# Projections in another order, the first combination moved into the second attention's block, and the tail's orders changed

**Profiler page.** How to read it: one execution, slowest core, us unless ns; L and a number is a source line. 1 busy time by engine, 2 the same in 40 slices (tenths; PEclk the granted TensorE clock), 3 DMA queues, 4 the chain that set the end, 5 groups by cost and what they waited for, 6 DMA issues and landing times. The chain is left out here.

```text
span 1519.4 us, 23160 instructions
## 1 busy us (share of the span) xinstructions
PE 1401.9 (92%) x7248; PEld 923.4 (61%) x7248; DVE 783.0 (52%) x2194; ACT 656.5 (43%) x1444; POOL 547.2 (36%) x717
## 2 busy tenths in 40 slices
PE   6769999989996999998699999999999989999897
PEld 4446666667655777775344445444444857667786
DVE  6857777757711333322377677677555475311111
ACT  2436666653331223232356666666666022331121
POOL 1067878741770000004446547544443001221111
PEclk9979999999997999999699999999999999999999
DMA  6787554504565888976622212201100612101440
GB/s 202 226 246 196 158 192 156 180 10 146 215 249 177 283 281 283 284 240 201 230 72 84 68 58 77 77 28 47 38 29 1 168 56 91 41 32 55 155 156 23
DMA packets 176502, 209.31 MB, mean 138 GB/s; under 512 B 25285, under 2 KB 149993, under 8 KB 176400
## 3 DMA queue, kind: packets, MB, share of 16 engines
q1 hardware_dynamic: 141328, 153.93, 32.2%
q10 hardware_dynamic: 26624, 33.56, 6.1%
q0 software_dynamic: 8448, 20.55, 4.2%
HBM read 125.57 MB, written 84.97 MB: 139 GB/s over the span
## 5 line engine op out<-in xcount | busy, mean ns | idle before, releaser
L1188 POOL TENSOR_SCALAR a_prob<-a_prob,a_recip 128x512 f32<-128x512 f32 x256 | 174.1, 692 | 209.4 <-DVE a_recip L1312 208.9
L1356 ACT ACTIVATE a_prob<-a_ps_s,a_nmax 128x512 f32<-128x512 f32 x256 | 174.1, 686 | 88.3 <-DVE a_nmax L1307 80.4
L496 ACT ACTIVATE a_pT<-a_ps_t 128x512 f32<-128x512 f32 x256 | 150.3, 601 | 100.8 <-PE a_ps_t L436 91.5
L1307 DVE TENSOR_REDUCE a_nmax<-a_ps_s 128x1 f32<-128x512 f32 x256 | 163.6, 680 | 58.3 <-PE a_ps_s L1225 58.2
L416 POOL TENSOR_SCALAR a_low<-a_low,a_nmax 128x512 f32<-128x512 f32 x256 | 173.2, 693 | 56.6 <-DVE a_nmax L473 56.6
L1234 PEld LDWEIGHTS a_ps_t<-c_ident,a_prob 128*128 128x128 f32 x1024 | 111.0, 142 | 103.8 <-issue 62.1
L436 PE MATMUL a_ps_t<-c_ident,a_low 128*128 128x128 f32 x1024 | 155.1, 274 | 1.6 <-POOL a_low L416 1.6
L1234 PE MATMUL a_ps_t<-c_ident,a_prob 128*128 128x128 f32 x1024 | 142.1, 282 | 3.7 <-POOL a_prob L1188 3.2
L436 PEld LDWEIGHTS a_ps_t<-c_ident,a_low 128*128 128x128 f32 x1024 | 128.9, 142 | 25.6 <-POOL a_low L416 4.1
L982 DVE COPY e_xT<-e_ps_x 128x512 f32<-128x512 f32 x64 | 44.2, 691 | 184.9 <-PE e_ps_x L898 184.9
L909 PE MATMUL e_ps_h<-e_xT,e_w 128*128 128x256 f32 x512 | 130.9, 400 | 2.9 <-DMA e_w<-in_L_ffn_w 0.8
(11 more groups left out here) (254 smaller groups left out, 2169.4 us busy)
## 6 DMA issues: line engine op xcount, KB each, us to landing
scratch_xe<-a_blank SPq DMA_DIRECT2D x36, 512.0 KB, 4.6
e_rows<-scratch_xe SPq DMA_DIRECT2D x64, 256.0 KB, 4.0
e_w<-in_L_ffn_w SPq DMA_DIRECT2D x64, 256.0 KB, 2.8
scratch_y<-e_y ACTq DMA_DIRECT2D x64, 256.0 KB, 3.9
e_w<-in_L_ffn_w SPq DMA_DIRECT2D x64, 128.0 KB, 3.2
a_kT<-scratch_kT SPq DMA_DIRECT2D x16, 512.0 KB, 3.6
a_v<-scratch_v SPq DMA_DIRECT2D x16, 512.0 KB, 4.5
late_o<-in_L_ffn_inter_w SPq DMA_DIRECT2D x8, 1024.0 KB, 5.0
```

The costliest lines, as they stand in the source:

```text
L496: nc.scalar.activation(pT[n % 2][h][:, :, t * P:(t + 1) * P], ps_t[w % TB][:, :].rearrange("p (k s) -> p k s", k=NT), ACT.Exp).then_inc(s[ ...
L1188: nc.gpsimd.tensor_scalar(prob[w % PROBS][:, h, :], prob[w % PROBS][:, h, :], recip[:, 2 * w + h:2 * w + h + 1], 1.0, ALU.mult, ALU.mult). ...
L1307: nc.vector.tensor_reduce(nmax[:, 2 * u + h:2 * u + h + 1], ps_s[u % 2][h][:, :], AX, ALU.max, negate=True).then_inc(s["maxed"], 1)
L1356: nc.scalar.activation(prob[u % PROBS][:, h, :], ps_s[u % 2][h][:, :], ACT.Exp, bias=nmax[:, 2 * u + h:2 * u + h + 1], accum_out=total[:, ...
```

**Timings so far.**

| | before |
|---|---|
| time, median of 3 | 1518.24 us (1516.88 to 1519.33) |
| the profiled execution | 1521.23 us, its span 1519.4 us |
| TensorE matmuls busy | 1401.9 us (92% of the span) |
| VectorE busy | 783.0 us (52%) |
| ScalarE busy | 656.5 us (43%) |
| GpSimd busy | 547.2 us (36%) |
| moved by DMA | 209.31 MB |

**Reference program.**

```python
x = x + xattn0(layernorm(x), ctx, masks)        # 16 heads of 16, biases, softmax with both masks
x = x + ffn0(layernorm(x))                      # 64 experts, 4 per token, silu gate, at most 256 rows each
x = x + xattn1(layernorm(x), ctx)               # 16 heads of 64, no mask
x = x + ffn1(layernorm(x))                      # layer_norm, affine; top-1 of 8 experts with 256 places each,
                                                # beside a dense MLP 256-1024-256, mixed by a softmax of 2
def ffn1(x):
    a = layer_norm(x) * nw + nb
    combine, dispatch = top1_gate(a, wg, capacity=256)
    expert_out = gelu(dispatched(a) @ inter_w + inter_b) @ output_w + output_b
    mlp = gelu(a @ res_inter_w + res_inter_b) @ res_output_w + res_output_b
    coef = softmax(a @ res_coef)
    return mlp * coef[:, :1] + combined(expert_out) * coef[:, 1:] + x
```

**Modification.**

- Projections: keys are projected before the turned `x` is needed, values go to the banks of the turned context, the four batches of `x` have a buffer each and are all loaded at once, the statistics of batches 1 to 3 are taken together, each weight matrix and bias has a semaphore of its own, and `vp` is blanked on GpSimd.
- The combination block is gone. Its gathers, sums and norm, and the last 18 key and value tiles, stand at the head of the second attention's block, which has eight buffers for those tiles (in `pT[1]`) in place of four, and waits for each token tile's four gathers by themselves. `o`, `ctx`, `wk` and `wv` now live through the kernel, and `o1` lies in them.
- Tail: two buffers for the turned input, the next batch's turn between the products of the MLP, gelu of batch 0 ahead of its exponentials, the first expert's rows turned inside the last MLP product, three row buffers for the experts, and each expert's turn ahead of the second product of the expert before.

```diff
--- before.py
+++ after.py
+        tx, tc, pq, pk = ([st.ps(f"{n}{k}") for k in range(KD)] for n in ("tx", "tc", "pq", "pk"))
+        s_x = [s[f"x_in{b}"] for b in range(B)]
...
+                load_w("v")
+                load_w("q")
+                for b in range(1, B):
+                    load_x(b)
+                sp.dma_start(bv[:, :], io["L0_xattn_b_v"].rearrange("(a f) -> a f", a=1).to_broadcast([P, D])).then_inc(s["bias_v"], 16)
+                load_c(1)
                 sp.dma_start(mask[:, :, :], io["mask_1x1xSxS2_fk0"].rearrange("x y (t p) s -> p (x y t) s", p=P)).then_inc(s["mask_in"], 16)
...
+                for b in range(B):
+                    sp.wait_ge(s["k_split"], b + 1)
+                    sp.dma_start(d["kp"][b].rearrange("j (k p) s -> p (j k) s", p=P),
+                                 kp[:, :, :, :].rearrange("p j k s -> p (j k) s")).then_inc(s["k_saved"], 16)
+                    sp.wait_ge(s["v_out"], NT * b + NT)
+                    for q in range(QUADS):
+                        sp.dma_start(d["v0"][b, q].rearrange("(t p) f -> p t f", p=P),
+                                     vp[:, :, 4 * q:4 * q + 4, :].rearrange("p t h f -> p t (h f)")).then_inc(s["v_saved"], 16)
+                    if b + 2 < B:
+                        load_c(b + 2)
+                    sp.wait_ge(s["q_split"], b + 1)
+                    sp.dma_start(d["qp"][b].rearrange("j (k p) s -> p (j k) s", p=P),
+                                 qp[:, :, :, :].rearrange("p j k s -> p (j k) s")).then_inc(s["q_saved"], 16)
+                for n, count in (("k_saved", B), ("q_saved", B), ("v_saved", QUADS * B)):
+                    sp.wait_ge(s[n], 16 * count)
...
+                nc.gpsimd.memset(vp[:, :, :, :].rearrange("p t h f -> p (t h f)"), 0.0).then_inc(s["blank"], 1)
...
+                pool.wait_ge(s["k_split"], B)
...
+                    if b >= 1:
+                        pe.wait_ge(s["v_out"], NT * b)
                     for k in range(KD):
                         for t in range(NT):
...
-                    pe.wait_ge(s["v_out"], NT * b + NT)
+                def turn_x(b):
+                    pe.wait_ge(s["scaled"], b + 1)
...
-                            last = nc.tensor.matmul(tx[t // 2][:, (t % 2) * D:(t % 2 + 1) * D], c["ctx"][:, b, k, t * P:(t + 1) * P],
+                            last = nc.tensor.matmul(tc[t // 2][:, (t % 2) * D:(t % 2 + 1) * D], c["ctx"][:, b, k, t * P:(t + 1) * P],
...
+                turn_c(0)
+                for b in range(B):
+                    keys(b)
+                    turn_x(b)
+                    values(b)
+                    queries(b, 0)
+                    if b == 0:
+                        queries(b, 1)
+                    if b + 1 < B:
+                        turn_c(b + 1)
+                    if b >= 1:
+                        queries(b, 1)
...
+                def scale(b):
+                    for t in range(NT):
+                        i = b * NT + t
+                        last = v.tensor_scalar(x[b][:, t, :], x[b][:, t, :], mv[:, i, 0:1], rstd[:, i:i + 1], ALU.subtract, ALU.mult)
+                    last.then_inc(s["scaled"], 1)
...
+                scale(0)
+                dve.wait_ge(s["bias_qk"], 32)
+                v.tensor_scalar(bq4[:, :], bcol["q"][:, :], DH0 ** -0.5, None, ALU.mult).then_inc(s["bias_scaled"], 1)
+                statistics(1, B)
+                dve.wait_ge(s["bias_v"], 16)
+                for b in range(B):
+                    dve.wait_ge(s["k_out"], 2 * KD * (b + 1))
+                    split(k1, kp, rest[0]).then_inc(s["k_split"], 1)
+                    dve.wait_ge(s["blank"], 2)
+                    if b >= 1:
+                        dve.wait_ge(s["v_saved"], 16 * QUADS * b)
                     for t in range(NT):
                         if t % 2 == 0:
                             dve.wait_ge(s["v_mm"], NT // 2 * b + t // 2 + 1)
-                        nc.vector.tensor_tensor(vp[:, t, :, 0:DH0],
-                                                tx[t // 2][:, (t % 2) * D:(t % 2 + 1) * D].rearrange("p (h f) -> p h f", h=HEADS),
-                                                bv[:, :].rearrange("p (h f) -> p h f", h=HEADS), ALU.add).then_inc(s["v_out"], 1)
-                    dve.wait_ge(s["out"], 4 * KD * b + 2 * KD)
-                    dve.wait_ge(s["parts_saved"], b * 32 + 32)
-                    split(k1, kp, rest[0]).then_inc(s["k_split"], 1)
-                    dve.wait_ge(s["out"], 4 * KD * b + 4 * KD)
+                        v.tensor_tensor(vp[:, t, :, 0:DH0],
+                                        tc[t // 2][:, (t % 2) * D:(t % 2 + 1) * D].rearrange("p (h f) -> p h f", h=HEADS),
+                                        bv[:, :].rearrange("p (h f) -> p h f", h=HEADS), ALU.add).then_inc(s["v_out"], 1)
+                    if b == 0:
+                        deviations(1, B)
+                    if b + 1 < B:
+                        scale(b + 1)
+                    dve.wait_ge(s["q_out"], 2 * KD * (b + 1))
                     split(q1, qp, rest[1]).then_inc(s["q_split"], 1)
-                dve.sem_inc(s["v_out"], NT)
-                dve.sem_inc(s["k_split"], 1)
...
-            if i >= 4:
-                act.wait_ge(self.saved[i % 4], 16 * (i // 4))
-            self.nc.scalar.copy(self.buf[i % 4][:, :], self.banks[i % len(self.banks)][:, :]).then_inc(self.out, 1)
+            if i >= self.depth:
+                act.wait_ge(self.saved[i % self.depth], 16 * (i // self.depth))
+            self.nc.scalar.copy(self.buf[i % self.depth], self.banks[i % len(self.banks)][:, :]).then_inc(self.out, 1)
...
+    def wait_saved(self, engine):
+        for i in range(self.depth):
+            engine.wait_ge(self.saved[i], 16 * len(range(i, self.count, self.depth)))
...
                 gate(BODIES - 1, DEEP - 1)
...
+        first = c["x2_first"]
+        kv = KeyValue(nc, st, c, d, KV_EARLY, 4 * ITEMS, [bank for pair in ps_s for bank in pair], [pT[1][:, h, t, :] for h in range(2) for t in range(NT)])
...
                 def load_kv(n):
+                    if n == KV_EARLY // 4:
+                        kv.wait_saved(sp)
...
...
+                for r in range(R):
+                    nc.gpsimd.indirect_dma_start(out=rows[:, r, :], out_offset=None, in_=d["y0"],
+                                                 in_offset=bass.IndirectOffsetOnAxis(ap=c["slots0"][:, 0, r:r + 1], axis=0),
+                                                 ).then_inc(s[f"first_rows{r // TOP0}"], 16)
+                pool.wait_ge(s["first_added"], 1)
...
+                kv.make(pe, kv.count)
+                pe.wait_ge(s["first_added"], 2)
+                for k in range(KD):
+                    for t in range(NT):
+                        op = nc.tensor.transpose(ps_t[k][:, t * P:(t + 1) * P], xn[:, t, k * P:(k + 1) * P], c["ident"][:, :])
+                    op.then_inc(s["first_turned"], 1)
+                pe.wait_ge(s["first_out"], KD)
                 for g, bank in enumerate((ps_o, ps_p)):
                     project(0, g, bank)
+                pe.wait_ge(kv.out, kv.count)
                 def scores(u):
...
                         dve.wait_ge(s["pv"], pair - 1)
                     nc.vector.tensor_copy(pT[pair % 2][:, 0, :, t * P:(t + 1) * P],
                                           ps_t[0][:, :].rearrange("p (k s) -> p k s", k=NT)).then_inc(s["evac_d"], 1)
+                dve.wait_ge(s["first_in"], 16)
+                for t in range(NT):
+                    dve.wait_ge(s[f"first_rows{t}"], 16 * TOP0)
+                    for j in range(TOP0):
+                        i = t * TOP0 + j
+                        nc.vector.scalar_tensor_tensor(out=first[:, t, :], in0=rows[:, i, :], scalar=c["weights0"][:, 0, i:i + 1],
+                                                       in1=first[:, t, :], op0=ALU.mult, op1=ALU.add)
+                        nc.vector.drain()
+                    op = nc.vector.bn_stats(nb[0][:, t, :], first[:, t, :])
+                op.then_inc(s["first_added"], 1)
+                nc.vector.drain()
+                for part in range(2, 8):
+                    op = layer_norm_part(nc, part, first, *nb, xn, 1e-5)
+                op.then_inc(s["first_added"], 1)
+                dve.wait_ge(s["first_turned"], 2)
+                nc.vector.tensor_copy(xT[0][:, 1, :], ps_t[1][:, :]).then_inc(s["first_out"], 1)
                 for m in range(ROUNDS + 1):
...
+                kv.take(act, kv.count)
+                act.wait_ge(s["first_turned"], 1)
+                nc.scalar.copy(xT[0][:, 0, :], ps_t[0][:, :]).then_inc(s["first_out"], 1)
+                kv.leave(act, kv.count - 1)
...
+                    if t == 0 and pair == 1:
+                        kv.wait_saved(act)
...
-        rows = [st.sb(f"rows{i}", [P, HALVES, D]) for i in range(2)]
+        rows = [st.sb(f"rows{i}", [P, HALVES, D]) for i in range(ROWS)]
         bases = [st.sb(f"bases{i}", [P, HALVES, XW]) for i in range(2)]
...
```

(123 more changed lines are left out.)

234 lines of the change are left out of this document (87 added, 147 removed).

**Predicted.** The prediction took TensorE, filling 92% of the span, as the bound, so only gaps between products could go. Projections 4 us, combination 12.5 us and tail 20 us were summed to 36 us: 1518.2 - 36 = 1482 us, range 1471 to 1494 us.

**Outcome.** Faster: a run takes 3.3% less time than it did.

| | before | after |
|---|---|---|
| time, median | 1517.93 us (1516.88 to 1519.33, 4 runs) | 1469.52 us (1466.46 to 1470.88, 4 runs) |
| ratio after to before, 95% interval | | 0.9668 (0.9649 to 0.9686) |
| span of the profiled execution | 1519.4 us | 1468.9 us |
| TensorE matmuls busy | 1401.9 us (92%) | 1385.1 us (94%) |
| VectorE busy | 783.0 us | 777.2 us |

The kernel is 48.4 us faster by the medians and 50.5 us by the two spans. One run further down, of the kernel with the experts' turns put back, took 1639.65 us at a granted clock of 0.841 against 0.975 to 0.980 in its other three, and is left out of every number here.

The account below looks back on a forecast made before the run.

Parts of the forecast that it names:

- the three places of the gain: Projections 4 us, combination 12.5 us and tail 20 us less, 36 us in sum.
- The tail: 20 us predicted: Tail: the 5.85 us wait, most of 10.5 us before the experts, three 1.2 us waits and smaller items go, 20 us.
- a few: Tail: a few products run at full rate after gaps, counted within the 20 us without a size of their own.
- The projections: 4 us predicted: Projections: joined statistics and batch 0's keys during the first norm let TensorE set the pace, 4 us less.
- two costs against the gain: Projections: statistics wait for all of x, second context turned after the first values are out; no separate sizes, net gain 4 us.
- as was argued: Projections: VectorE, about 15 us per batch against TensorE's 13 us, stops setting the pace; TensorE sets it.
- 1.5 us were predicted: Projections' end: last keys saved before the last queries are done, some 1.5 us less between last query product and last split.
- The combination: 12.5 us predicted: Combination: sums follow gathers tile by tile, query-weight wait and block's end go; scores start near 727 us, 12.5 us less.
- The loads that now start with the attention: Attention's start, part of the strongest opposing case: loads issued there delay the gathers; no separate size; slower given 0.03.
- A lower granted clock through fewer gaps: Whole kernel, same opposing case: TensorE gets a lower clock in longer stretches, 3% gives 1524 us; slower given 0.03.

**Why the prediction was wrong.**

The direction held, and so did the three places of the gain, but the time fell outside the range: 1469.5 us against 1482 us predicted, with 1471 us as the lower end. Two terms of the sum were too small, and one a little too large. Neither of the two misses would have left the range by itself: with the tail's alone the sum gives 1472.2 us, with the projections' alone 1477.4 us.

**The main cause of the speed-up** is that waits of TensorE are gone, above all in the tail. Of the 50.5 us between the two traces 33.7 us are time in which TensorE had no product, and 16.8 us are the same products taking less time in all. The tail gave 29.8 us, the combination 11.4 us and the projections 8.65 us; the second attention gave 1.1 us and the rest lost 0.5 us.

**The tail: 20 us predicted, 29.8 us measured; this is the main step that failed.** The prediction added up the waits (5.85 us behind the exponentials, 10.5 us ahead of the experts, three of 1.2 us for the turned input), which comes to 19.95 us. It did name products that run at full rate after the gaps, but called them a few, and the sum has next to nothing for them.
- The granted clock stood at 0.82 to 0.90 in the three second products of the MLP that follow a wait for the turned input, and at 0.67 in the first expert's 16 products. In the changed kernel all four ran at 1.00. These 8.0 us are most of what was missing.
- That these waits take part in it was shown by two kernels. With only the turns of batches 1 to 3 put back ahead of their scores the tail took 9.4 us more. Half of that were the waits, half slower second products (13.9, 16.9 and 15.6 us in place of 13.9 us each). With two unused products placed in each of these waits the order of everything else was the same, all three took 13.9 us at a clock of 1.00, and the tail was 4.3 us shorter although it did more work. Over all traces the clock fell in 12 of 14 places with such a wait and in none of 18 where products stood in it.
- The length of a wait doesn't decide it. Waits of 1.3 us behind four transposes and ahead of wide products, six before and six in the kernel with the experts' turns put back, left the clock at 1.00 in all twelve.
- The other 1.8 us are what a wait costs beyond its listed length. An expert took 15.78 us before and 14.25 us after, 1.5 us less per turn where the wait was put down at 1.3 us. With the experts' turns alone put back the tail took 10.3 us more.
- The sign of the lower clock stood in the profile before: the same 64 products took 15.8, 15.6 and 17.0 us behind the waits and 14.1 us for the last batch. The prediction did not compare the four.

**The projections: 4 us predicted, 8.65 us measured.** With the projections of before put back alone the next stage began 8.46 us later and the kernel took 7.9 us more.
- The prediction set two costs against the gain: the statistics now wait for all of `x`, and the second context is turned only after the first values are out. The first cost nothing: the statistics ran without a wait from 14.8 to 18.8 us, so the loads had already landed. The second was 0.88 us of idle TensorE.
- The keys of batch 0 went into the wait of 6.44 us that TensorE had before, during the first norm. The second batch's turn began at 23.75 us in place of 29.27 us. These 5.5 us are the bulk.
- From there to the end of the last query product it took 42.7 us before and 40.0 us after. VectorE had worked without a wait from 19 to 66 us before; after, it waits 3.0 to 3.4 us for the queries of each of the last three batches, so it no longer sets the pace, as was argued.
- The last split ended 5.3 us behind the last query product in place of 6.0 us. That is 0.7 us where 1.5 us were predicted. Behind it 0.3 us were lost.

**The combination: 12.5 us predicted, 11.4 us measured; the step held.** The scores start 45.8 us behind the end of the experts' last product, where it was 57.2 us before and 44.7 us in the prediction; the missing 1 us is the change of blocks, with 4.56 us of idle TensorE against 3.52 us. With the old block put back alone this stretch was 9.1 us longer and the kernel 7 us slower. With only the wait for all gathers put back it was 11.4 us longer (59.5 us, 59.4 us before): 8 us for sums and norm that begin later, and 3.7 us for a turn and two projections at a granted clock of 0.58, behind 9.84 us of idle TensorE. So the sums that follow the gathers carry this gain: without them, moving the block and its early weight loads gained nothing in this stretch.

**The rivals.** The loads that now start with the attention did not hold up the gathers much: from the first gather to the last sums it took 25.4 us against 24.9 us before, and 23.5 us with the old block put back, at a DMA share of 0.90 against 0.56 in the stretch. A lower granted clock through fewer gaps did not come either: the mean rose from 0.965 to 0.976. The effect of fewer gaps on the clock was the opposite of what that rival supposed.

The Trainium skill, page "TensorE: Matmul & The Clock Gate", section "Part 4: PE-mode transpose", says that a transpose does not count as TensorE being busy in the way a product does. The runs fit this in part. In the tail the lower clock came where a wait stood behind a turn, and it did not come where products stood between the turn and the score. But behind four transposes and a wait of 1.3 us it stayed at 1.00, and no kernel here has a turn directly ahead of a score, so what the turn itself adds isn't shown. The same page, section "What's actually happening", says that how many products run slowly before the clock rises varies from run to run of the same kernel. The traces point the same way: behind the wait for the first turned input, which the changed kernel and its six variants have alike, the first 32 products of the MLP took 16.9 us in five of the seven, 15.7 us in one and 14.0 us in another.

**What stays open.** Why the clock fell in two of three places when the turns were put back and in three of three before isn't settled, and each is seen in one profile. Gelu of batch 0 ahead of its exponentials, which ended the wait of 5.85 us, was not put back alone: its size is read from the two traces. The four parts that were put back alone add up to 37.3 us of the 50.5 us. The spread of 9 us in masked attention, routing and experts, which no kernel here alters, wasn't followed up. It is the reason why differences of 2 or 3 us are taken here from a stretch and not from the medians.

**What to carry to other kernels.**

- A wait of TensorE can cost more than its length, where the products behind it run at a lower clock. Compare equal groups of products with each other (here 15.8, 15.6, 17.0 and 14.1 us for the same 64), read the granted clock of each stretch, and add the difference to the wait.
- Where the wait can't be removed, real products placed in it can pay: here two unused ones in each of three waits gave 4.3 us back.
- Sums that follow their gathers tile by tile hide all but the last tile. Joining two blocks without that gained nothing here.

**What the runs showed of the hardware.**

- A wait of 1.16 us between eight transposes (1.04 us) and narrow products (128x10, 1.9 us) stands in 14 places of the eight traces. In 12 of them the products behind ran at a granted clock below 1.00: 0.82 to 0.90 over 15 to 17 us in eleven, and 0.68 over 5.3 us, up to the next wait, in one. In two it stayed at 1.00. Where products stood in place of the wait it stayed at 1.00 in all 18.
- Waits of 1.3 us behind four transposes and ahead of wide products left it at 1.00 in all twelve places. One of 1.95 us in such a place was followed by 0.67 over 5.2 us.
- A gap of 2.07 us that stood between wide products and a turn left the clock at 1.00, and one of 9.84 us was followed by 0.58 over the next 10 us. So in these traces the length of a gap alone doesn't tell whether the clock falls.
- The same unaltered stages took 585.6 to 594.7 us in eight traces of one program family. In two of them TensorE's granted clock between 460 and 511 us was 0.98 and 0.86.
